# GRU gates of a graph layer computed channel-major instead of position-major

**Profiler page.** How to read it: one execution, slowest core, us unless ns; L and a number is a source line. 1 busy time by engine, 2 the same in 40 slices (tenths; PEclk the granted TensorE clock), 3 DMA queues, 4 the chain that set the end, 5 groups by cost and what they waited for, 6 DMA issues and landing times.

```text
span 409.6 us, 4518 instructions; the slowest of 8 cores (397.3 to 409.6 us)
## 1 busy us (share of the span) xinstructions
PE 359.8 (88%) x1565; PEld 271.3 (66%) x1565; DVE 321.7 (79%) x487; ACT 142.2 (35%) x241; POOL 165.1 (40%) x109
## 2 busy tenths in 40 slices
PE   3999684999778909959999899999999999999993
PEld 0356583878666707528876578678788777778882
DVE  2328679987988999999979967675866777876885
ACT  1467843624132033240347613222432243232121
POOL 1202381864569957450125724020232342432242
PEclk9999976999999956867888878888888899999997
DMA  7999910000000000003536411110331222001010
GB/s 214 257 317 299 318 61 0 0 2 3 22 0 2 0 1 1 0 2 102 180 106 201 127 54 41 38 51 2 84 98 39 77 78 77 26 29 38 27 51 26
DMA packets 19535, 31.24 MB, mean 76 GB/s; under 512 B 2200, under 2 KB 11864, under 8 KB 19512
## 3 DMA queue, kind: packets, MB, share of 16 engines
q1 hardware_dynamic: 19224, 30.88, 24.5%
q10 hardware_dynamic: 288, 0.08, 0.1%
HBM read 26.76 MB, written 4.19 MB: 76 GB/s over the span
## 4 chain that ended last, share of the span: by engine, by line
PE 50%; DVE 29%; issue 13%; ACT 5%; DMA 1%; POOL 0%; DVEq 0%; POOLq 0%; SPq 0%; ACTq 0%
PE f_pY L83 30%; PE f_pT L83 6%; PE f_pH L83 3%; PE f_pY L907 3%; DVE y L726 2%; PE f_pY L927 2%; DVE Dt L682 2%; ACT E L1336 2%; DVE res L1521 2%; PE f_pH L1631 2%; PE f_pT L1610 1%; ACT whi L427 1%; DMA w<-in_l_w 1%; DVE outt L1536 1%; ACT Dhi L492 1%
## 5 line engine op out<-in xcount | busy, mean ns | idle before, releaser
L83 PE MATMUL f_pY<-Dhi,whi 128*128 128x512 f32 x140 | 59.8, 427 | 24.9 <-DVE wlo L649 16.2
L1268 POOL TENSOR_TENSOR Alo<-E,Ahi 128x512 fp32r<-128x512 f32 x32 | 43.7, 1370 | 56.0 <-ACT Ahi L1347 56.0
L380 POOL TENSOR_TENSOR Dlo<-Dt,Dhi 128x1036 fp32r<-128x1036 f32 x16 | 50.9, 3205 | 28.9 <-ACT Dhi L492 28.9
L83 PE MATMUL f_pY<-Dlo,whi 128*128 128x512 f32 x140 | 58.6, 419 | 0.0
L83 PE MATMUL f_pY<-Dhi,wlo 128*128 128x512 f32 x140 | 58.1, 415 | 0.0
L83 PEld LDWEIGHTS f_pY<-Dhi,whi 128*128 128x128 f32 x140 | 28.5, 204 | 36.0 <-DVE wlo L649 18.1
L1480 DVE TENSOR_TENSOR E<-E,adj 128x512 f32<-128x512 f32 x32 | 28.2, 883 | 24.9 <-ACT E L1336 24.8
L1274 POOL TENSOR_TENSOR n_rstd<-n_veps,half 128x1 f32<-128x1 f32 x16 | 8.8, 552 | 81.4 <-DVE n_veps L1528 81.4
L492 ACT CAST Dhi<-Dt 128x1036 fp32r<-128x1036 f32 x18 | 18.2, 1056 | 67.1 <-DVE Dt L682 27.8
L83 PEld LDWEIGHTS f_pY<-Dhi,wlo 128*128 128x128 f32 x140 | 28.7, 205 | 6.7
L83 PEld LDWEIGHTS f_pY<-Dlo,whi 128*128 128x128 f32 x140 | 28.7, 205 | 6.1
(11 more groups left out here) (234 smaller groups left out, 918.8 us busy)
## 6 DMA issues: line engine op xcount, KB each, us to landing
adj<-in_adjT SPq DMA_DIRECT2D x32, 256.0 KB, 2.9
w<-in_l_w SPq DMA_DIRECT2D x10, 512.0 KB, 11.9
even<-in_conv_w SPq DMA_DIRECT2D x2, 1152.0 KB, 20.0
x<-in_x SPq DMA_DIRECT2D x4, 512.0 KB, 19.4
odd<-in_conv_w SPq DMA_DIRECT2D x2, 1024.0 KB, 20.5
n_x<-x_scratch SPq DMA_DIRECT2D x16, 128.0 KB, 2.3
out<-outt SPq DMA_DIRECT2D x16, 128.0 KB, 1.9
wstg<-in_w_ih SPq DMA_DIRECT2D x4, 384.0 KB, 4.3
```

The costliest lines, as they stand in the source:

```text
L83: last = nc.tensor.matmul(out, a, b, start=start and k == 0, stop=stop and k == len(steps) - 1)
L380: nc.gpsimd.tensor_tensor(Dlo[:, a, ch, :, 0:DW], Dt[:, a, ch, :, 0:DW], Dhi[:, a, ch, :, 0:DW].bitcast(F32), ALU.subtract).then_inc(dl, 1)
L1268: nc.gpsimd.tensor_tensor(Alo[:, a], E[:, n % 4], Ahi[:, a].bitcast(F32), ALU.subtract).then_inc(alo_r, 1)
```

**Starting point.**

| | before |
|---|---|
| time, median of 3 (lowest to highest) | 402.46 us (402.05 to 403.52) |
| the profiled execution, span of its slowest core (core 5) | 409.6 us |
| the same execution, core 3 | 400.2 us, mean granted clock 0.947 |
| core 5's mean granted clock | 0.878 |
| core 5: TensorE / VectorE / ScalarE / GpSimd busy | 88% / 79% / 35% / 40% |
| chain that ended last, core 5 | PE 50%, DVE 29%, issue 13%, ACT 5% |

**Reference program.**

```python
h = relu(bn1(conv1d(xc, conv1_w, 0)))            # xc = x transposed
h = bn2(conv1d(h, conv2_w, 8))                   # 17 taps
x_conv = transpose(relu(h + xc))
s = x @ w_se.T + b_se
dist = sq[:, :, None] + sq[:, None, :] - 2.0 * einsum('bnd,bmd->bnm', s, s)
A = exp(-dist) * mask                            # mask = adj
msg = relu(x @ w_msg.T + b_msg)
x_nmp = einsum('bnm,bmd->bnd', A, msg)
gi = concatenate([x_conv, x_nmp], -1) @ w_ih.T + b_ih
gh = x @ w_hh.T + b_hh
r = sigmoid(gi[..., :d] + gh[..., :d])
z = sigmoid(gi[..., d:2*d] + gh[..., d:2*d])
n = tanh(gi[..., 2*d:] + r * gh[..., 2*d:])
out = layernorm(x + (1 - z) * n + z * x)
```

**Modification.** The weights' 128x128 blocks become the stationary matrix and 512 positions move. A block is half a graph: 8 fills (`FILL`), one per step, alternate between two banks. ScalarE adds each bias (now one value per partition) inside its activation. x is summed from its high and low parts on chip, so the store of x to DRAM and its reload go. The result is channel-major; 8 TensorE transposes per block bring it back to positions into the banks pP, where statistics (VectorE) and the norm (ScalarE) read it, one block later in the steps; the last block is normalized after everything else.

```diff
-                for bs, ks, ready in UNITS:
-                    sp.wait_ge(x1r, ready)
-                    for b in bs:
-                        at = slice(ks[0], ks[-1] + 1)
-                        sp.dma_start(t["x1"][b][:, at, :], x1[:, b, at, :]).then_inc(x_st, 16)
...
+    FILL = [("hid", 0), ("hid", 1), ("r", 0), ("r", 1), ("in", 0), ("in", 1), ("z", 0), ("z", 1)]
...
+    def block_at(b, n):
+        g = 2 * b - 1 + n // NT
+        return g if g >= 0 else None
...
     def scalar(act):
...
-        def tanh_rz(g_b, g_k):
-            nc.scalar.activation(th[:, :], rz[:, :], ACT.Tanh, scale=0.5).then_inc(th_r, 1)
-        def tanh_n(g_b, g_k):
-            nc.scalar.activation(nn[:, :], n_arg[:, :], ACT.Tanh).then_inc(n_r, 1)
+        def halve_hidden(g, c):
+            act.wait_ge(g_m, NF * g + c + 1)
+            if g:
+                act.wait_ge(t_r, 2 * g)
+            nc.scalar.activation(hid[:, c, :], pG[c][:, :], ACT.Identity, scale=0.5, bias=hid_bias[:, c:c + 1]).then_inc(hid_r, 1)
+        def tanh_r(g, c):
+            act.wait_ge(g_m, NF * g + 2 + c + 1)
+            nc.scalar.activation(rn[:, c, :], pG[c][:, :], ACT.Tanh, scale=0.5, bias=rz_bias[:, c:c + 1]).then_inc(r_r, 1)
+        def tanh_n(g, c):
+            act.wait_ge(na_r, 2 * g + c + 1)
+            nc.scalar.activation(rn[:, c, :], rn[:, c, :], ACT.Tanh, bias=gbias[:, 0, 2 * DC + c:2 * DC + c + 1]).then_inc(n_r, 1)
+        def tanh_z(g, c):
+            act.wait_ge(g_m, NF * g + 6 + c + 1)
+            nc.scalar.activation(zz[c][:, :], pG[c][:, :], ACT.Tanh, scale=0.5, bias=rz_bias[:, DC + c:DC + c + 1]).then_inc(z_r, 1)
+        def norm(g):
+            act.wait_ge(g_o, g + 1)
+            if g:
+                act.wait_ge(o_st, 16 * 2 * g)
+            for k in range(BT):
+                nc.scalar.activation(outt[:, k, :], pP[k // 2][:, k % 2 * D:(k % 2 + 1) * D], ACT.Identity,
+                                     scale=rstd[:, k:k + 1], bias=offset[:, k:k + 1]).then_inc(o_r, 1)
...
     def vector(v):
...
+        def sum_x(g):
+            nc.vector.tensor_tensor(xu[:, :, :], xhi[:, b, :, sl].bitcast(F32), xlo[:, b, :, sl].bitcast(F32),
+                                    ALU.add).then_inc(x_r, 1)
+        def r_times_hidden(g, c):
+            nc.vector.scalar_tensor_tensor(rn[:, c, :], rn[:, c, :], 1.0, hid[:, c, :], ALU.add, ALU.mult).then_inc(t_r, 1)
+        def arg_n(g, c):
+            nc.vector.tensor_tensor(rn[:, c, :], pG[c][:, :], rn[:, c, :], ALU.add).then_inc(na_r, 1)
+        def mix(g):
+            nc.vector.tensor_tensor(wsum[:, :, :], xu[:, :, :], rn[:, :, :], ALU.add).then_inc(w_r, 1)
+            v.wait_ge(w_r, g + 1)
+            nc.vector.tensor_tensor(xu[:, :, :], xu[:, :, :], rn[:, :, :], ALU.subtract).then_inc(u_r, 1)
+        def update(g, c):
+            nc.vector.scalar_tensor_tensor(xu[:, c, :], zz[c][:, :], 1.0, xu[:, c, :], ALU.add, ALU.mult).then_inc(v_r, 1)
+            v.wait_ge(v_r, 2 * g + c + 1)
+            nc.vector.scalar_tensor_tensor(wsum[:, c, :], xu[:, c, :], 0.5, wsum[:, c, :], ALU.mult, ALU.add).then_inc(res_r, 1)
+        def statistics(g):
+            for k in range(BT):
+                v.wait_ge(tp_m, 2 * g + k // 2 + 1)
+                nc.vector.bn_stats(stats[:, k, :], pP[k // 2][:, k % 2 * D:(k % 2 + 1) * D]).then_inc(g_s, 1)
...
     def tensor(pe):
...
+        def gate(g, i):
+            b, h, sl = half_of(g)
+            kind, c = FILL[i]
+            cs = slice(COLS[kind] + c * P, COLS[kind] + (c + 1) * P)
+            bank_free(g, kind, c)
+            xs = [(whhh[:, k, cs], whhl[:, k, cs], xhi[:, b, k, sl], xlo[:, b, k, sl]) for k in range(DC)]
+            conv = [(wihh[:, k, cs], wihl[:, k, cs], chi[:, h, k, :], f.ylo[:, k, b, sl]) for k in range(DC)]
+            nmp = [(wihh[:, DC + k, cs], wihl[:, DC + k, cs], mhi[:, h, k, :], mlo[:, h, k, :]) for k in range(DC)]
+            if kind == "hid":
+                products(nc, pG[c][:, :], xs).then_inc(g_m, 1)
+                return
+            if kind != "in":
+                products(nc, pG[c][:, :], xs, stop=False)
+            if i == 2:
+                pe.wait_ge(cl_r, 2 * b + h + 1)
+            products(nc, pG[c][:, :], conv, start=kind == "in", stop=False)
+            if i == 2:
+                pe.wait_ge(nl_r, 4 * b + 2 * h + 2)
+            products(nc, pG[c][:, :], nmp, start=False).then_inc(g_m, 1)
+        def transpose_out(g):
+            pe.wait_ge(res_r, 2 * g + 2)
+            if g:
+                pe.wait_ge(o_r, BT * g)
+            for k in range(BT):
+                for c in range(DC):
+                    ins = nc.tensor.transpose(pP[k // 2][:, k % 2 * D + c * P:k % 2 * D + (c + 1) * P],
+                                              wsum[:, c, k * P:(k + 1) * P], f.ident[:, :])
+                if k % 2:
+                    ins.then_inc(tp_m, 1)
...
-                if has_gates(gates, p):
-                    (gate_n if n % 2 else gate_rz)(*gate_tile(b, p))
+                if g is not None:
+                    gate(g, n % NT)
+                if n % NT == 4 and not first(b):
+                    if n == 4:
+                        pe.wait_ge(mg_t, 4 * b + 4)
+                    transpose_out(g - 1)
...
-            for k in range(4, NT):
-                gate_rz(B - 1, k)
-                gate_n(B - 1, k)
+            for i in range(NF):
+                gate(NBLK - 1, i)
+                if i == 2:
+                    transpose_out(NBLK - 2)
+            transpose_out(NBLK - 1)
```

More of the change, by code:

```diff
@@ L260, in whole_program @@
         NU = len(UNITS)
-        X1_STORES = 16 * sum(len(u[0]) for u in UNITS)
         def span(e):
@@ L1026, in nodes_stage @@
     rows = f.spare.sb("rows", [LR, 6])
-    stats = f.spare.sb("n_stats", [P, 6])
-    mv = f.spare.sb("n_mv", [P, 2])
+    stats = f.spare.sb("n_stats", [P, BT, 6])
+    mv = f.spare.sb("n_mv", [P, BT, 2])
     mark = f.spare.sb("n_mark", [P, 1])
-    veps = f.spare.sb("n_veps", [P, 1])
-    rstd = f.spare.sb("n_rstd", [P, 1])
+    veps = f.spare.sb("n_veps", [P, BT])
+    rstd = f.spare.sb("n_rstd", [P, BT])
+    offset = f.spare.sb("n_offset", [P, BT])
+    gbias = f.spare.sb("gbias", [P, 2, 3 * DC])
+    rz_bias = f.spare.sb("rz_bias", [P, 2 * DC])
+    hid_bias = f.spare.sb("hid_bias", [P, DC])
     wmstg = Region(nc, f.spare.end, 2048).sb("wmstg", [P, DC, D])
@@ L1036, in nodes_stage @@
     msgl = f.even.sb("msgl", [P, NT, D], F32R)
-    outt = f.even.sb("outt", [P, 2, D])
     mt_ = f.h.sb("mt", [P, 2, 2 * D])
+    ss_place = Region(nc, f.h.end, 2 * 4 * H2)
     ss = f.h.sb("ss", [SK, 2, H2])
+    outt = ss_place.sb("outt", [P, BT, D])
     vhi = f.h.sb("vhi", [LR, H2])
     vlo = f.h.sb("vlo", [LR, H2])
+    vt_place = Region(nc, f.h.end, 2 * 4 * H2)
     vt = f.h.sb("vt", [LR, 2, H2])
+    wsum = vt_place.sb("wsum", [P, DC, H2])
     Lr = f.p.sb("Lr", [LR, N], F32R)
@@ L1060, in nodes_stage @@
     stage_b = Region(nc, f.stream_hi[2].end, 2 * 4 * W3)
-    th = f.stream_hi[2].sb("th", [P, 2 * D])
-    n_arg, nn, old, new, res, upd = [f.stream_hi[2].sb(n, [P, D]) for n in ("n_arg", "nn", "old", "new", "res", "upd")]
+    rn = f.stream_hi[2].sb("rn", [P, DC, H2])
+    hid = f.stream_hi[2].sb("hid", [P, DC, H2])
     mlo = f.stream_lo[2].sb("mlo", [P, 2, DC, H2], F32R)
@@ L1104, in nodes_stage @@
     nl_r = m.sem("n_nmp_lo_ready")
[L1105 to L1112, removed]
+    g_m = m.sem("n_gate_multiplied")
+    hid_r = m.sem("n_hidden_halved")
+    r_r = m.sem("n_r_tanh")
+    z_r = m.sem("n_z_tanh")
+    t_r = m.sem("n_r_hidden")
     na_r = m.sem("n_n_arg")
-    old_s = m.sem("n_old_scaled")
-    old_r = m.sem("n_old_ready")
-    new_r = m.sem("n_new_share_ready")
     n_r = m.sem("n_n_ready")
-    g_f = m.sem("n_update_ready")
-    g_r = m.sem("n_residual_ready")
+    x_r = m.sem("n_x_summed")
+    w_r = m.sem("n_x_plus_n")
+    u_r = m.sem("n_x_minus_n")
+    v_r = m.sem("n_z_share")
+    res_r = m.sem("n_residual_ready")
+    tp_m = m.sem("n_residual_transposed")
     g_s = m.sem("n_stats_ready")
@@ L1123, in nodes_stage @@
     g_p = m.sem("n_rstd_ready")
+    g_o = m.sem("n_offset_ready")
     o_r = m.sem("n_out_ready")
-    o_st = [m.sem(f"n_out_stored{k}") for k in range(2)]
+    o_st = m.sem("n_out_stored")
     gate_weights = [(t["w_ih"][:, k, :], wihh[:, k, :], wihl[:, k, :]) for k in range(XK)]
@@ L1142, in nodes_stage, with half_of @@
     GATE_AT = {1: NM + 2, 2: NM + 3, 4: NM + 4, 5: NM + 5}
[L1144 to L1177, removed]
+    FILL = [("hid", 0), ("hid", 1), ("r", 0), ("r", 1), ("in", 0), ("in", 1), ("z", 0), ("z", 1)]
+    NF = len(FILL)
+    COLS = {"r": 0, "z": D, "hid": 2 * D, "in": 2 * D}
+    NBLK = 2 * B
+    def block_at(b, n):
+        g = 2 * b - 1 + n // NT
+        return g if g >= 0 else None
+    def half_of(g):
+        b, h = divmod(g, 2)
+        return b, h, slice(h * H2, (h + 1) * H2)
     def sync(sp):
@@ L1189, in load_adj, with store @@
```

(232 more changed lines are left out.)

47 lines of the change are left out of this document (27 added, 20 removed).

**Estimate beforehand.** In the second half TensorE was taken to set the pace or nearly, VectorE's chain leading by only 0.64 us a pair. With 7.7 us gained and 9 lost, the forecast was 403.5 us, range 396.5 to 410.5.

**After the run.** The edit cost 3.2% of the run time.

The time went from 402.61 us (median of 4 runs, 402.05 to 403.52) to 415.84 us (4 runs, 414.89 to 418.09): the ratio is 1.032, with a 95% interval from 1.0275 to 1.0364. The change made the kernel 13 us slower.

The account below looks back on a forecast made before the run.

Parts of the forecast that it names:

- slower as the likeliest outcome: Whole kernel: slower given chance 0.42, against 0.34 for faster by over 0.5% and 0.24 for within 0.5%.
- The step that failed: At two block starts the gather waits for VectorE's low parts behind six products instead of twelve: about 2 us lost.
- The gain in the steps: Steps of both graphs: 7.7 us gained from VectorE's lead, narrow products made wide, and the dropped broadcast bias sum.
- the transposes: In the steps: 32 new TensorE transposes, six of which took at most 0.82 us, cost about 2 us.
- Its first term: Second batch, some eight pairs of steps: VectorE's chain leads TensorE by 0.64 us a pair; removing that gains 3.4 us.
- the wide products that replace narrow ones: Gate products: nine wide replace eighteen narrow per pair, saving TensorE about 0.27 us; 2.2 us over the second batch.
- the first graph's half: First batch's four pairs of steps: 1.1 us gained, plus about 1 us from the dropped broadcast bias sum.
- the bias sum of 1.8 us: Broadcast bias sum that VectorE no longer makes (1.8 us): gives about 1 us.
- The longer end: After the last product: four tiles left instead of one, 10.7 us instead of 6.7, 0.9 of transposes ahead: 5 us more.
- The named way to slower: Denser TensorE keeps a reduced clock longer; at 0.81 a pair of steps takes 11.7 us, the kernel about 409 us.

**Why the prediction was wrong.**

The forecast was 403.5 us, about 1 us more than before, with a range up to 410.5 us and slower as the likeliest outcome. The kernel took 415.8 us, against 402.6 us before.

**The main cause of the 13 us is the order of a block's eight fills.** Each block begins with its two lightest fills, six products each, exactly where TensorE has to cover the longest waits for the operands of the next gather (the product of A with the messages): at the first block, and between the two graphs. The kernel before had a tile's 18 products there. With only the order changed, the two r fills first and the two hidden fills behind them, at equal work, the kernel took 405.4 us: about 10 of the 13.2 us come from this one thing (10.4 by the two times, 9.9 when each is taken against the kernel before in its own series). The 3.3 us left over the kernel before are a longer end less a small gain in the steps. The cost of the order has two parts, idle time and a slower clock, and the traces of the changed kernel tell them apart. Measured from the first gather, through the second graph's first distance matmuls, to the last gather, core 3 took 70.9 + 90.8 us and core 0 68.7 + 94.8 us; with the order changed core 3 took 67.3 + 88.0 and core 0 67.5 + 87.9. Between the graphs both cores had the same 2.4 us without work. Core 3 kept its clock and lost 90.8 - 88.0 = 2.8 us, about the 12 products that were missing (12 x 0.23); core 0's clock fell to half in the idle time, and it lost 6.9. At the first block, where both stood idle for 5.4 us, it was the other way round: core 3, at half the clock until 240 us, lost 3.6 us, and core 0, whose clock was back at 1.00 by 238 us, lost 1.2. The slowest core sets the time.

**The step that failed** was the sentence that "at two block starts the gather waits for VectorE's low parts behind six products instead of twelve: about 2 us". The mechanism was named, and it was the right one, but the size was off by a factor of four (8.4 us on the median core, by the run with only the order changed), for three reasons. First, a place was missed. Twelve products stood ahead of this wait in the kernel before at the starts in the middle of a graph, so these seem to be the two that were meant; the one in the second graph costs next to nothing (0.07 us idle at 332 us on core 3), while the passage between the graphs, where the low part of the messages is ready only 8.1 us after the first distance matmuls, behind the tanh of z and the previous block's update, was not counted at all. Second, at the first block TensorE did wait for VectorE's low parts, as forecast, but it stood idle for 5.4 us where the kernel before had 3.1, which alone is more than the 2 us put down for both starts. Third, an idle TensorE was priced by its idle time alone, without the half clock behind it.

**The gain in the steps** was put at 7.7 us less 2 for the transposes. With the order changed, the steps were 1.7 us shorter than before. So of the 10.4 us by which the steps missed the forecast (6.7 us longer, not 3.7 shorter), 6.4 are the failed step above and 4.0 this gain. Its first term, 3.4 us of VectorE's lead, is 0.64 us times some five pairs of steps, not the eight that the sentence names, which would make 5.1. The lead of VectorE was real and did go: eight undisturbed steps took 42.2 us instead of 43.9. But the forecast said 41.2 (4 x (10.98 - 0.64 - 0.27) + 0.87 of transposes): it priced the wide products that replace narrow ones as in an unbroken row, 18 in 4.19 us, and in a step that starts anew 18 took 4.33. And the first graph's half gave nothing (67.3 us to the second graph with the order changed, 67.2 before), where 2.1 us had been counted. About 1 us of that was for the bias sum of 1.8 us that VectorE no longer makes; but three small bias operations took its place, straight ahead of the low parts that TensorE waits for, and they took 2.4 us.

**The longer end was right.** Forecast: 10.7 us behind the last product instead of 6.7, and 0.9 us of transposes, 5 us in all. Measured: 11.4 us behind the last product, and 5.5 us more from the last gather to the end. Working the last block's z and its norm in two halves took 2.1 us of it back, from 405.4 to 403.3 us, on top of the order of the fills. What remains over the kernel before, 1.2 us in the same comparison, is a longer end (2.6 us) less shorter steps (1.7 us), within what these cuts resolve.

**The named way to slower** was a longer stretch at a granted clock of 0.81 because TensorE works more densely. It was the wrong way round: the clock that cost time here was 0.50, and it came when TensorE had nothing to do. In the dense steps from 300 to 390 us the changed kernel was granted 1.00 on all eight cores.

**What to carry to other kernels.**

When work is cut into pieces of different weight that fill waits of other engines, the heavy piece belongs where the wait is longest; equal totals and a lighter second engine say nothing about that. At every seam (first use, next input, end) compare the length of the wait with the work that the bottleneck engine holds in that place, in both kernels, and price an idle TensorE with the slow clock behind it. A coarser unit of work also lengthens the serial end: count what is left after the last product. And where a profile puts a wait down to one engine, check it against the waits in the program: at the first block it named GpSimd, whose part had been ready 2.4 us earlier.

**What the runs showed of the hardware.**

Idle times of a few microseconds cost TensorE more than themselves. In 2.43 us without work on core 0 of the changed kernel the granted clock fell to 0.50, that is 1.2 GHz, and it stayed there until after 294 us, with products of 512 columns starting 0.43 us apart (287.21, 287.64) instead of 0.23; in 5.39 us at the first block core 3's fell too, and it was 0.50 until 240 us. Less was enough in the kernel before: behind 1.18 and 1.94 us without work, with six products between them, core 3's products started 0.43 us apart from 235.03 to 237.59. It is not certain to happen: the same 2.4 us left cores 1, 3 and 5 at 1.00 between the graphs, while cores 0, 2, 4, 6 and 7 were slowed there.

The Trainium skill, in "TensorE: Matmul & The Clock Gate" (section "Part 1: The HAM clock gate"), states the two rates of 1.2 and 2.4 GHz, and that matmuls of 512 columns start 426.7 ns apart at the lower and 215.7 ns apart at the higher one. The trace agrees on the lower rate (0.43 us); at the higher one the products here came 0.23 us apart, a little slower than the page has it.
